# Packed halves in the sorted table, a new order of the sections, and products that nothing reads

## The diff under test

ScalarE and VectorE now split r into halves before the scatter (`high_r`, `low_r`), and each 32-bit word of the table holds the two 16-bit halves of one number. A tile is transposed as words straight into its place, and TensorE reads the high or the low halves with a step of two elements. `rows_high` and `rows_low` are gone, there are four places for transposed tiles instead of three, and two for loaded ones instead of four. `AT`, the start of each batch, the number of tiles in each step and the order within a section are new. The products for the bias stand ahead of the first transposes. `keep_busy` puts six 128x512 products, written to a PSUM bank that nobody reads, in front of five waits of each batch, between the first projection and the section `bounds_at`. With `FIRST = 0`, `AT_FIRST` is not used.

```diff
-    XB = 3
-    XA = 4
+    XB = 4
+    XA = 2
...
-        "load_x": 0, "stats_x": 16, "root_x": 20, "norm_x": 21, "turn_x_0": 22, "turn_x_1": 24, "high_x_0": 25,
...
+        "load_x": 39, "stats_x": 44, "root_x": 45, "norm_x": 56, "bias": 57, "turn_x_0": 59, "turn_x_1": 60,
+        "high_x_0": 63, "high_x_1": 63, "low_x_0": 64, "low_x_1": 65, "project_0": 66, "projected_0": 67,
...
+        "copy_r_1": 85, "high_r": 86, "logits": 88, "exponentials": 88, "low_r": 88, "choose": 91, "ranks": 92,
+        "place": 95, "scatter_0": 95, "scatter_1": 97, "list_tiles": 98, "scatter_2": 100,
...
+    START = (0, 12, 24, 36, 47, 59, 71, 83, 95, 107, 119, 131, 143, 155, 166, 178)
+    FIRST = 0
-    TILES_IN_STEP = [0, 0, 0, 2, 4, 4, 4, 4, 4, 3, 4, 3, 5, 4, 3, 5, 4, 4, 14]
-    TILES_FROM = 59
+    TILES_IN_STEP = [0, 0, 0, 4, 3, 4, 3, 4, 4, 4, 4, 4, 4, 5, 5, 2, 2, 4, 15]
+    TILES_FROM = 97
...
-                pool.wait_ge(s_r, CT * (b + 1))
+                pool.wait_ge(s_rlo, b + 1)
...
+            def high_r(b):
+                act.wait_ge(s_r, CT * (b + 1))
                 if b >= 2:
                     act.wait_ge(s_rows[b % 2], scattered(b - 2, b % 2))
-                normed(b, 2, r[b % 2], xb[b % NX], s_r_rstd, s_r)
+                act.copy(r_high[b % 2], r[:]).then_inc(s_rhi, 1)
...
-            def rows_high(j):
-                act.wait_ge(s_turn, j + 1)
-                if j >= XB:
-                    act.wait_ge(s_hid, 2 * (j - XB + 1))
-                act.copy(xt[j % XB][:, 0:KD, :], xtf).then_inc(s_xth, 1)
...
+            def r_low_rows(b):
+                dve.wait_ge(s_rhi, b + 1)
+                dve.tensor_tensor(r_low[b % 2], r[:], r_high[b % 2], ALU.subtract).then_inc(s_rlo, 1)
...
-                dve.transpose(xtf.rearrange("p k (b t) -> p b k t", t=B32), xa[j % XA][:, :, :, :]).then_inc(s_turn, 1)
-
-            def rows_low(j):
-                dve.wait_ge(s_xth, j + 1)
-                dve.tensor_tensor(xt[j % XB][:, KD:2 * KD, :], xtf, xt[j % XB][:, 0:KD, :],
-                                  ALU.subtract).then_inc(s_xtl, 1)
+                if j >= XB:
+                    dve.wait_ge(s_hid, 2 * (j - XB + 1))
+                dve.transpose(xt_words[j % XB].rearrange("p k (b t) -> p b k t", t=B32),
+                              xa[j % XA][:, :, :, :]).then_inc(s_turn, 1)
...
+            def keep_busy(at):
+
+                if section("project_0", 0) < at < bounds_at:
+                    for _ in range(IDLE_PRODUCTS):
+                        pe.matmul(HB[3][:, :], wih[:, 0, 0:P], wih[:, 0, 0:HB[3].shape[1]], start=True, stop=True)
...
-                            pe.matmul(out_ap, w1h[:, k, cols], xt[i][:, k, :], start=(k == 0), stop=False)
-                            pe.matmul(out_ap, w1h[:, k, cols], xt[i][:, KD + k, :], start=False, stop=False)
+                            pe.matmul(out_ap, w1h[:, k, cols], xt_halves[i][:, k, :, 0], start=(k == 0), stop=False)
+                            pe.matmul(out_ap, w1h[:, k, cols], xt_halves[i][:, k, :, 1], start=False, stop=False)
...
+            pe.wait_ge(s_wi, 48)
+            bias_products(0, NC)
             pe.wait_ge(s_pool0, 18)
...
+            bias_products(NC, 2 * NC).then_inc(s_bias_mm, 1)
             turn_x(0, 0)
             turn_x(0, 1)
-            pe.wait_ge(s_wi, 48)
-            for j in range(2 * NC):
...
                 for b in due("project_0", at):
+                    keep_busy(at)
                     project(b, 0)
...
+                    keep_busy(at)
+                    turn_r(b, 0)
...
+                    keep_busy(at)
+                    unproject(b, 0)
...
+                    keep_busy(at)
+                    turn_x(b, 0)
...
+                    keep_busy(at)
+                    router(b)
```

More of the change, by code:

```diff
@@ L84, in build @@
     AT = {
-        "load_x": 0, "stats_x": 16, "root_x": 20, "norm_x": 21, "turn_x_0": 22, "turn_x_1": 24, "high_x_0": 25,
[4 rows of a table removed]
[L90 to L93, removed]
-    }
@@ L95, in build @@
-    WEIGHTS_AT = {"load": 30, "squares": 37, "scale": 39, "low": 42}
+        "load_x": 39, "stats_x": 44, "root_x": 45, "norm_x": 56, "bias": 57, "turn_x_0": 59, "turn_x_1": 60,
[3 rows of a table added]
+        "projected_5": 72, "scan": 72, "clip_gate": 73, "gated": 73, "high_z": 74, "low_z": 75,
+        "unproject_0": 75, "unproject_1": 76, "clip_out_0": 77, "root_out": 79, "norm_out": 79,
+        "clip_out_1": 79, "stats_out": 79, "store": 79, "gain": 81, "root_r": 82, "residual": 82,
+        "stats_r": 82, "turn_r_0": 83, "norm_r": 83, "copy_r_0": 84, "turn_r_1": 84, "router": 85,
@@ new lines, in build @@
+        "copy_r_1": 85, "high_r": 86, "logits": 88, "exponentials": 88, "low_r": 88, "choose": 91, "ranks": 92,
+        "place": 95, "scatter_0": 95, "scatter_1": 97, "list_tiles": 98, "scatter_2": 100,
+    }
+    AT_FIRST = {
+        "load_x": 0, "stats_x": 13, "logits": 23, "turn_x_1": 24, "root_x": 27, "store": 29, "projected_4": 31,
+        "unproject_0": 33, "choose": 37, "bias": 40, "place": 41, "projected_3": 43, "low_x_1": 43,
+        "router": 44, "gain": 45, "clip_in": 45, "low_r": 46, "project_0": 48, "projected_2": 50,
+        "project_4": 50, "project_5": 52, "scatter_0": 53, "project_3": 57, "unproject_1": 57, "clip_gate": 59,
+        "low_z": 60, "norm_x": 60, "turn_x_0": 61, "exponentials": 61, "clip_out_0": 62, "turn_r_0": 63,
+        "ranks": 65, "stats_out": 66, "norm_r": 77, "high_x_0": 78, "stats_r": 78, "root_r": 80, "low_x_0": 80,
+        "high_r": 80, "projected_5": 85, "projected_0": 86, "root_out": 86, "copy_r_1": 91, "project_2": 92,
+        "scan": 98, "project_1": 99, "scatter_2": 101, "high_z": 102, "gated": 102, "list_tiles": 104,
+        "residual": 106, "turn_r_1": 107, "high_x_1": 108, "clip_out_1": 111, "copy_r_0": 116,
+        "projected_1": 134, "scatter_1": 145, "norm_out": 153,
+    }
@@ L103, in build, with section @@
              "turn_x_0": 1, "turn_x_1": 1, "high_x_0": 1, "high_x_1": 1, "low_x_0": 1, "low_x_1": 1}
+    def section(name, b):
+        return START[b] + (AT_FIRST if b < FIRST else AT)[name]
     def due(name, at):
-        b, rest = divmod(at - AT[name], SECTIONS)
-        return (b,) if rest == 0 and AHEAD.get(name, 0) <= b < NB else ()
+        return [b for b in range(AHEAD.get(name, 0), NB) if section(name, b) == at]
     def weights_due(name, at):
@@ L128, in thirds_left @@
         return [divmod(t, 3) for t in range(3 * NT - behind, 3 * NT)]
-    TURN_AHEAD, HIGH_AHEAD, LOW_AHEAD = 3, 3, 2
-    turned_with, high_with = {}, {}
+    TURN_AHEAD = 2
+    turned_with = {}
     load_order, load_from = [], 0
     for j in range(NT):
-        earliest = placed_by[j] * SECTIONS + AT["scatter_2"] + 3
+        earliest = section("scatter_2", placed_by[j]) + 0
         turn = max(3 * j - TURN_AHEAD, 0, min(t for t, at in third_at.items() if at >= earliest + 1))
[L137 to L142, removed]
+        assert turn <= 3 * j, j
+        turned_with.setdefault(turn, []).append(j)
         load_from = max(load_from, third_at[3 * max(0, j - 3)], earliest)
@@ L240, in build @@
         wo_raw = o[:, 0:NC, :]
+        r = sb("r", [P, CT, D])
         r_t = sb("r_t", [P, KD, L])
@@ L262, in build @@
         rbuf = [sb(f"rbuf{i}", [P, CT, RW], I32) for i in range(2)]
-        r = [rbuf[i][:, :, 0:D].bitcast(F32) for i in range(2)]
+        r_halves = [rbuf[i][:, :, 0:D].bitcast(F16).rearrange("p c (d h) -> p c d h", h=2) for i in range(2)]
+        r_high = [r_halves[i][:, :, :, 0] for i in range(2)]
+        r_low = [r_halves[i][:, :, :, 1] for i in range(2)]
         r_token = [rbuf[i][:, :, D:D + 1] for i in range(2)]
@@ L294, in build @@
                      for i in range(2)] for n in range(2))
-        xt = [stage[i][:, n, :].bitcast(F16).rearrange("p (k q) -> p k q", k=2 * KI)[:, KI:2 * KI, :]
-                  for i in range(2) for n in range(2)][0:XB]
-        xtf = stage[1][:, 1, I2 // 2:I2].rearrange("p (k t) -> p k t", k=KD)
+        xt_words = [stage[i][:, n, I2 // 2:I2].rearrange("p (k t) -> p k t", k=KD) for i in range(2) for n in range(2)]
+        xt_halves = [v.bitcast(F16).rearrange("p k (t h) -> p k t h", h=2) for v in xt_words]
         act_tile = stage2[0][:].rearrange("p k d -> p (k d)").rearrange("p (k q) -> p k q", k=KI)
@@ L307, in build @@
         m_bias = PM[:, 128:128 + 2 * NC]
-        m_viol = PM[:, 140:141]
+        m_viol = HB[2][:, 0:1]
         m_square = HB[0][:, 0:2]
@@ L409, in build @@
         s_rows = [sem(f"s_rows{i}") for i in range(2)]
+        s_rhi = sem("s_rhi")
+        s_rlo = sem("s_rlo")
         s_tiles = sem("s_tiles")
@@ L417, in build @@
         s_turn = sem("s_turn")
-        s_xth = sem("s_xth")
-        s_xtl = sem("s_xtl")
         s_hid = sem("s_hid")
@@ L446, in build @@
         SETUP = 16
+        IDLE_PRODUCTS = 6
         OWN_OPS = 8
@@ L535, in _ @@
                     load_w2(e)
+                for b in due("load_x", at):
```

(167 more changed lines are left out.)

5 lines of the change are left out of this document (2 added, 3 removed), and 6 rows, old and new, of the table AT.

## What the kernel has to compute

```
x = x + ssm(layernorm(x))        # W_in 256 -> 2*384, scan over 512 steps, tanh gate, W_out 384 -> 256, layer norm
r = layernorm(x)
probs = softmax(r @ router_w.T); two best of 8 experts, their weights in combine
h = einsum('td,eid->tei', r, w1)                 # 256 -> 2*512
y = h[..., 512:] * silu(h[..., :512])
x = x + einsum('tei,ehi,te->th', y, w2, combine) # 512 -> 256
```

## The kernel as it stood

| | before |
|---|---|
| time, median of 3 runs | 987.06 us (985.07 to 987.51) |
| the profiled execution: its own time, its span | 984.99 us, 983.2 us |
| TensorE busy (PE) | 874.7 us, 89% |
| VectorE busy (DVE) | 730.0 us, 74% |
| ScalarE busy (ACT) | 575.6 us, 59% |
| GpSimd busy (POOL) | 499.2 us, 51% |
| TensorE's share of the chain that ended last | 56% |

### One profiled run, no edit

How to read it: one execution, slowest core, us unless ns; L and a number is a source line. 1 busy time by engine, 2 the same in 40 slices (tenths; PEclk the granted TensorE clock), 3 DMA queues, 4 the chain that set the end, 5 groups by cost and what they waited for, 6 DMA issues and landing times.

```text
span 983.2 us, 25517 instructions
## 1 busy us (share of the span) xinstructions
PE 874.7 (89%) x7033; PEld 701.8 (71%) x7033; DVE 730.0 (74%) x1866; ACT 575.6 (59%) x963; POOL 499.2 (51%) x454
## 2 busy tenths in 40 slices
PE   4847648569899999999999999999999999999994
PEld 3434525436787887778777887788878888888883
DVE  5778797878979797979788978878776655555551
ACT  4686576446656666675757576755555544455441
POOL 3031653633546574748384756655756534343333
PEclk9858667578999999999999999999999999999997
DMA  7352552433365445644654555445646565434410
GB/s 255 71 175 86 152 188 50 109 81 84 94 94 122 77 108 91 140 81 90 108 117 82 114 97 100 94 77 96 105 89 114 93 137 87 71 58 63 70 21 0
DMA packets 160195, 96.86 MB, mean 99 GB/s; under 512 B 105664, under 2 KB 153664, under 8 KB 160064
## 3 DMA queue, kind: packets, MB, share of 16 engines
q0 software_dynamic: 35040, 42.63, 25.2%
q1 hardware_dynamic: 125024, 52.59, 22.2%
HBM read 41.73 MB, written 46.88 MB: 90 GB/s over the span
## 4 chain that ended last, share of the span: by engine, by line
PE 56%; DVE 20%; ACT 8%; issue 6%; POOL 3%; DVEq 3%; ACTq 1%; DMA 1%; SPq 1%; POOLq 0%
PE HB L1351 9%; PE HB L1354 9%; PE HB L1352 9%; PE HB L1366 4%; PE HB L1368 4%; PE HB L1370 4%; DVE stats L827 3%; PE PM L1276 2%; DVEq L1061 2%; ACT rbuf L643 2%; PE PG L1308 2%; DVE stage L1066 2%; PE PU L1253 2%; PE PG L1309 2%; PE PG L1311 2%
## 5 line engine op out<-in xcount | busy, mean ns | idle before, releaser
L607 POOL DMA_INDIRECT out<-stage,tb x142 | 230.8, 1626 | 170.1 <-ACT stage L736 110.8
L1351 PE MATMUL HB<-stage,w1h 128*128 128x256 f16 x1136 | 281.4, 274 | 5.8 <-issue 2.8
L1352 PE MATMUL HB<-stage,w1h 128*128 128x256 f16 x1136 | 281.3, 274 | 0.0
L1354 PE MATMUL HB<-stage,w1l 128*128 128x256 f16 x1136 | 218.5, 274 | 0.0
L1066 DVE SCALAR_TENSOR_TENSOR stage<-HB,up_scale,stage 128x512 f32<-128x512 f32 x142 | 106.3, 748 | 145.3 <-ACT stage L719 101.9
L586 POOL TENSOR_TENSOR rstd<-var,mhalf 128x4 f32<-128x4 f32 x48 | 65.9, 1373 | 257.3 <-DVE var L907 130.6
L576 POOL DMA_INDIRECT placed_rows<-rbuf,slot x128 | 153.7, 1200 | 41.3 <-issue 36.7
L727 ACT CAST stage<-stage 128x512 f16<-128x512 f32 x142 | 87.4, 615 | 136.7 <-DVE stage L1066 136.7
L719 ACT ACTIVATE stage<-HB,w_inv 128x512 f32<-128x512 f32 x142 | 97.4, 686 | 72.9 <-PE HB L1354 60.7
L1351 PEld LDWEIGHTS HB<-stage,w1h 128*128 x1136 | 111.9, 98 | 28.2 <-issue 11.2
L1352 PEld LDWEIGHTS HB<-stage,w1h 128*128 x1136 | 111.8, 98 | 16.6
(11 more groups left out here) (195 smaller groups left out, 1573.6 us busy)
## 6 DMA issues: line engine op xcount, KB each, us to landing
xa<-placed_rows SPq DMA_DIRECT2D x284, 64.0 KB
xb<-x SPq DMA_DIRECT2D x16, 512.0 KB, 4.3
stage<-w_t SPq DMA_DIRECT2D x8, 1024.0 KB, 5.0
xb<-bout POOLq DMA_DIRECT2D x16, 512.0 KB, 6.2
out<-xb SPq DMA_DIRECT2D x16, 512.0 KB, 3.0
stage<-w_t SPq DMA_DIRECT2D x8, 512.0 KB, 5.8
placed_rows<-pad_row SPq DMA_DIRECT2D x9, 266.0 KB, 3.9
out<-stage,tb POOLq DMA_INDIRECT x142, 3.9
```

Of the source, the lines that this page charges most:

```text
L607: pool.indirect_dma_start(out=out_rows, out_offset=bass.IndirectOffsetOnAxis(ap=tb_token[n][:, g, :], axis=0), in_=y_out[i][:, g, :], in_o ...
L1351: pe.matmul(out_ap, w1h[:, k, cols], xt[i][:, k, :], start=(k == 0), stop=False)
L1352: pe.matmul(out_ap, w1h[:, k, cols], xt[i][:, KD + k, :], start=False, stop=False)
L1354: ins = pe.matmul(out_ap, w1l[:, k, cols], xt[i][:, k, :], start=False, stop=(k == KD - 1))
```

## Timing with the edit

Slower: a run takes 2.1% more time than it did.

The kernel became slower: 1008.3 us (median of 4 runs, 1003.4 to 1009.5) against 987.0 us, a ratio of 1.021 with a 95% interval of 1.017 to 1.025. The profiled execution took 1007.5 us.

The account below looks back on a forecast made before the run. TensorE was taken as the limit from 300 us on, so time could come from the first 230 us: 3 + 16 - 4 + 4 = 19 us off 987.1, so 968 us, range 946 to 988 us.

Parts of the forecast that it names:

- The new order of the sections: In the rounds of batches at the start: may shorten or lengthen a round; nothing counted for it.
- The scattered 16-bit operands I expect to stream at the old rate: TensorE's reading of its scattered 16-bit operands: expected at the old rate, with no time in the sum.
- The idle products, 16 us off the rounds less 4 us of their own: First 230 us: full clock saves 4 us a round, 16 us in four, mostly through idle products, which cost 4 us.
- The bias products, moved ahead of the first transposes for 4 us: Ahead of the first transposes: moving them takes most of the 4.92 us they hold on the chain, 4 us.
- TensorE bounds the long stage, so lighter VectorE and ScalarE give about 3 us: From 300 us: work taken off VectorE and ScalarE removes only TensorE's idle, 1.6 us per 100 us; 3 us in all.
- The way to the other side: Long stage: new order makes TensorE idle 8 instead of 1.6 us per 100, adding 29 us, 997 us; chance of slower 0.16.

## Afterwards

### Why the prediction was wrong

The forecast was 968 us, 19 us faster; the kernel took 1008.3 us, 21 us slower. The main cause of the outcome is the new order of the sections together with the new start: with the packed table kept, the old order put back and no idle products the kernel took 990.5 us. The changed kernel without idle products took 1005.4 us, so the order costs 14 to 15 us (1.019 over 1.0047 is 1.4%; the medians differ by 14.9 us). The medians put the idle products at 2.9 us, within the scatter of the runs. The rest is the step of two elements, 9 us when it was put into the kernel before, of which the packed table with its buffers and the early bias products gives back 4 to 5 us.

**The new order of the sections: counted as nothing.** This is the step that failed: "The new order of the sections may shorten or lengthen a round; I count nothing for it." It lengthened both stages. At the start the store of a batch now stands right in front of an expert's weights on SyncE's queue, and holds them back until the batch's residual is done. Moving the loads one section forward sent them out 4 to 6 us earlier and brought the first tile from 223.1 to 217.8 us, where the old order has it (217.5 us). In time that gave 5.7 us, with overlapping ranges; with the halves read side by side in both kernels it gave 9.8 us (1002.6 to 992.8 us), with ranges apart. In the long stage TensorE's idle time from 250 to 760 us is 21.3 us with the new order and 8.9 us with the old one; which entries of the new table bring its waits was not tried one by one. The waits can be read in TensorE's instructions of the changed kernel; in brackets stands the idle time before each and what ended it:

```profile
290.09 0.28 PE L1377 MATMUL HB<-stage,w1h 128*128 128x256 f16 x1 [4.74 <-DVE stage L1073]
...
676.64 0.39 PE L1377 MATMUL HB<-stage,w1h 128*128 128x256 f16 x1 [2.61 <-ACT stage L752]
...
743.26 0.66 PE L1293 MATMUL PU<-ident,r 128*128 128x128 f32 x4 [3.08 <-ACT r L660]
```

The first wait is for a tile that had not come yet. The transfers that GpSimd issued just before, in order of time:

```profile
262.71 1.92 POOL L593 DMA_INDIRECT placed_rows<-rbuf,slot  x1 [0.30 <-issue]
264.93 1.87 POOL L624 DMA_INDIRECT out<-stage,tb  x1 [0.30 <-issue]
267.10 1.96 POOL L624 DMA_INDIRECT out<-stage,tb  x1 [0.30 <-issue]
...
273.31 2.66 POOL L624 DMA_INDIRECT out<-stage,tb  x1 [0.33 <-issue]
276.27 2.38 POOL L624 DMA_INDIRECT out<-stage,tb  x1 [0.30 <-issue]
...
280.25 0.98 POOL L593 DMA_INDIRECT placed_rows<-rbuf,slot  x1 [0.31 <-issue]
```

Four additions of finished tiles (out) stand between the scatters of a batch (placed_rows). On the chain its last scatter lands at 284.64 us (issued at 280.25, 4.39 us), the load of the tile follows at 287.03 us and the transpose after it. In the old order two additions stand there, and the last scatter is issued at 270.45 us. The new table asks for seven tiles in its first two steps of tiles, the old one for six, while five are complete until this batch is scattered; that this number is what brings the stall was argued and not tried by itself. Nor is this stall a loss by itself: the tile behind it, the sixth, begins at 290.1 us, and in the old order at 295.3 us. It is the sum of the waits that makes the stage longer.

**The clock behind each stall: not foreseen.** The mean granted clock just after these three waits, in stretches of 4 us of the changed kernel:

```profile
288.00:292.00 4.00, 1.91 (x11) 1.32 (x12) 2.73 (x5) 0.78 (x2) 0.00 (x0) 0.79 0.52 101
292.00:296.00 4.00, 4.00 (x24) 2.60 (x23) 3.72 (x27) 0.77 (x2) 1.44 (x3) 0.78 0.37 61
...
744.00:748.00 4.00, 3.95 (x21) 2.78 (x22) 1.67 (x3) 1.12 (x2) 3.08 (x4) 0.57 0.86 160
```

and 0.57 from 676 to 680 us. A mean of 0.57 is the lower of the clock's two levels, 1.2 GHz, for most of that stretch. So these waits were paid for twice: with the wait, and with work at half clock behind it. With the old order the clock fell once between 250 and 940 us, behind a wait of 2.2 us at 255.5 us:

```profile
256.00:260.00 4.00, 3.68 (x20) 2.45 (x19) 3.92 (x6) 1.88 (x4) 3.39 (x3) 0.57 0.78 205
```

Not every wait does it: with the earlier loads and the halves side by side, TensorE waited 2.76 us before 666.2 us, and the clock from 664 to 676 us stayed at 1.00.

**"The scattered 16-bit operands I expect to stream at the old rate": wrong.** A product of 256 columns begins every 113.7 ns with the step of two and every 109.3 ns without it, in the same kernel. The kernel before with the step alone went from 985.9 to 995.0 us. 4.4 ns over 3408 products would be 15 us; 9 us arrived. Of the difference 2.6 us are products that fill time in which TensorE waited before; the remaining 3 us or so were not traced. The Trainium skill, page "TensorE: Matmul & The Clock Gate", part 1, "Wait — 56ns, not 53.3ns?", gives the time of one product as its columns over 2.4 GHz and about 2.5 ns; by that page 256 columns make an estimate of 109.2 ns, and the trace agrees for the operand read side by side (109.3 ns). The Trainium skill, page "SBUF — State Buffer", "Door 1: The DMA port swizzle", puts the step that is free for 16-bit elements (bf16) at 8, because consecutive accesses to one line of 16 bytes run at full bandwidth. Here a step of 2 costs 4%, and the measurement decides.

**The idle products, 16 us off the rounds less 4 us of their own: wrong.** They lifted the granted clock (from 0.73 to 0.86 between 50 and 100 us), but without them the kernel took 1005.4 against 1008.3 us, and its first tile came 3 us earlier, which is no more than scatter. The rounds at the start hardly gained: the first became 4 us shorter (34.7 instead of 38.6 us), but without idle products it is 35.5 us in the new order; the third took 44.3 instead of 37.3 us, behind the late weights. On the chain that ended last the idle products themselves hold 8.3 us, six of them 2.58 us at half clock where the forecast had 1.3 us. The router, 3.6 us in each of the first four batches before, took 1.85, 2.21, 3.42, 1.85 and 3.58 us in the first five batches, so it was not always at full clock either. The forecast took work at half clock off the chain of a round without asking which load would become the next to wait for.

**The bias products, moved ahead of the first transposes for 4 us: half right.** The first projection begins at 17.96 instead of 20.83 us, 2.9 us earlier, and the first norm of r comes 2.4 us earlier (61.58 against 63.93 us). With the old order put back nothing of it is left at the first tile (217.5 against 217.6 us in the kernel before): the rounds between absorb it.

**TensorE bounds the long stage, so lighter VectorE and ScalarE give about 3 us: right, and a little small.** With the packed table in the old order TensorE's idle time from 250 to 760 us is 8.9 us, where the old table with the step had 12.7 us and the kernel before 15.3 us; the time is 990.5 us, 4.5 us under the old table with the step. The forecast took its 1.6 us of idle in 100 from one stretch, 300 to 400 us; over the stage the kernel before has 3.0 us in 100, so there was more to gain than it counted.

**The way to the other side** was named: a new order that makes TensorE wait in the long stage, 8 us in 100, for 997 us. It waits 4.2 us in 100 there, and the late start, the half clock behind the waits and the step come on top.

### What to carry to other kernels

A new static order is a change of its own, and here it was the largest one: look at each queue for what now stands in front of the transfers that the next stage needs (here a store in front of a load), and at how many tiles are ready when the first stage asks for them. Where one engine is busy nearly all the time, price the operand's access pattern in nanoseconds per instruction before counting what a packed layout saves on the others: 4 ns in 109 cost 9 us, and the packed table gave back 4 to 5 us. Before raising an engine's clock, look whether its work or a load ends the wait of each round; here a clock of 0.86 instead of 0.73 brought no time.

### What the runs showed of the hardware

The access pattern of TensorE's moving operand has a price: 256 16-bit columns with a step of two elements take 113.7 ns from one product to the next, and 109.3 ns side by side, at full granted clock in both. The clock also fell once in the changed kernel with no wait of more than 0.3 us in the 10 us before it, just after a router of sixteen 8-column products at 318.21 us:

```profile
316.00:320.00 4.00, 3.74 (x34) 3.29 (x33) 3.85 (x7) 2.17 (x4) 3.14 (x3) 1.00 0.32 99
320.00:324.00 4.00, 4.00 (x26) 2.87 (x26) 3.73 (x6) 4.00 (x6) 3.64 (x2) 0.63 0.19 68
```

No run here isolates why.
